# Layer 2 attention and the turning of the tokens put into one stage of a graph-and-experts kernel

### What does this kernel compute?

```python
def reference(x, src, dst, ...):
    x = x + gnn(_layernorm(x), edge_index, ...)        # two attention layers over a graph
    x = x + ffn(_layernorm(x)[None], ...)[0]           # gated experts, each a causal attention
    return x

# end of gnn, layer 2 (768 columns, one head):
h = gat_conv(h, edge_index, W2, a_src2, a_dst2, b2, 1, OUT_DIM, False)   # softmax-weighted sums + b2
h = layer_norm(h, g2, be2)                                               # (h - mean) * rsqrt(var) * g2 + be2
h = h + (h1 @ Wr2 + br2)

# start of ffn:
gate = softmax(relu(x @ Wg1 + bg1) @ Wg2 + bg2)
qk = x @ Wqk + bqk
ve = x @ Wv[e] + bv[e]                                                   # for each of three experts
```

### What does the change do?

`attend` and `turn_tokens` become one function, `attend_and_turn`. All ten blocks of `h` stay in SBUF and are normalized again where they lie; they are still stored as `x2` for the last stage. The shift row and the skip bias are added to the skip branch in the stage before. The first expert's query weights are loaded and split during the attention, and its key and value weights at the start of `run_experts`. The tensors in SBUF are laid out anew for this, which the excerpt leaves out.

```diff
 # attend_and_project, skip branch of a block (shift_row = shift_2 + b_skip, added up by GpSimd)
             def close_skip(b):
                 dve.wait_ge(skipped, b + 1)
                 dve.wait_ge(res_in[b % 2], 16 * (b // 2 + 1))
-                dve.tensor_tensor(out[b % 2][:, :], ps_s[:, 0:F2], out[b % 2][:, :], ALU.add).then_inc(skip_ready, 1)
+                if b == 0:
+                    dve.wait_ge(row_ready, 1)
+                dve.tensor_tensor(out[b % 2][:, :], ps_s[:, 0:F2], out[b % 2][:, :], ALU.add).then_inc(summed, 1)
+                dve.wait_ge(summed, b + 1)
+                dve.tensor_tensor(out[b % 2][:, :], out[b % 2][:, :], shift_row[:, :], ALU.add).then_inc(skip_ready, 1)
...
-                    pe.wait_ge(skip_ready, b)
+                    pe.wait_ge(summed, b)
...
 # attend -> attend_and_turn
-    STAGES = ("add_bias", "statistics", "center", "scale", "close")
+    STAGES = ("add_bias", "statistics", "center", "close", "recount")
+    EARLY = NB - WIDE
     stage_at = {end_of(b // WIDE) + 4 + b % WIDE * len(STAGES) + i: (stage, b)
-                for b in range(NB) for i, stage in enumerate(STAGES)}
+                for b in range(EARLY) for i, stage in enumerate(STAGES)}
...
+            for b in range(EARLY):                       # GpSimd
+                root_of_result(b)
+                root_of_token(b)
+                if b == 2:
+                    pool.wait_ge(q_high, 1)
+                    pool.tensor_tensor(w_q[1], raw, w_q[0], ALU.subtract)
+            for b in range(EARLY, NB):
+                root_of_result(b)
+            for b in range(EARLY, NB):
+                root_of_token(b)
...
-            def scale(b):
-                dve.wait_ge(gained, b + 1)
-                dve.scalar_tensor_tensor(out=h_of(b), in0=h_of(b), scalar=stats[:, b, 3:4], in1=shift_row,
-                                         op0=ALU.mult, op1=ALU.add).then_inc(scaled, 1)
             def close(b):
-                dve.wait_ge(scaled, b + 1)
+                dve.wait_ge(gained, b + 1)
                 dve.wait_ge(skip_in[b % 2], 16 * (b // 2 + 1))
-                dve.tensor_tensor(h_of(b), h_of(b), skip_t[b % 2][:, :], ALU.add).then_inc(h_ready, 1)
+                dve.scalar_tensor_tensor(out=h[:, b, :], in0=h[:, b, :], scalar=stats[:, b, 3:4],
+                                         in1=skip_t[b % 2][:, :], op0=ALU.mult, op1=ALU.add).then_inc(h_ready, 1)
+            def recount(b):
+                moments(again, b, h_ready, recounted, mean_ready)
...
+            a, z = EARLY, NB - 1                         # VectorE, behind the 50 units
+            invert(ROUNDS - 1)
+            low_token(0)
+            add_bias(a)
+            statistics(a)
+            low_token(1)
+            add_bias(z)
+            statistics(z)
+            low_token(2)
+            center(a)
+            close(a)
+            recount(a)
+            low_token(3)
+            center(z)
+            close(z)
+            recount(z)
+            for b in range(4, NB):
+                low_token(b)
...
+            def shift(b):                                # ScalarE
+                act.wait_ge(scale_ready, b + 1)
+                act.wait_ge(h_out[b], 16)
+                act.activation(h[:, b, :], h[:, b, :], ACT.Identity, scale=again[:, b, 3:4], bias=again[:, b, 5:6]
+                               ).then_inc(xn_ready, 1)
...
+            act.wait_ge(used, UNITS)
+            high_token(0)
+            take(ROUNDS - 1)
+            for b in range(1, NB):
+                high_token(b)
+                if b in (1, 2):
+                    shift(EARLY - 3 + b)
+                if b == 5:
+                    for c in range(EARLY, NB):
+                        shift(c)
...
+            pe.wait_ge(taken, ROUNDS - 1)                # TensorE, behind the 50 units
+            for b in range(6):
+                transposes(b)
+            pe.wait_ge(taken, ROUNDS)
+            pe.wait_ge(gate_split, 1)
+            gate_hidden(0, 4)
+            for b in range(6, NB):
+                transposes(b)
+            gate_hidden(4, 8)
             gate_logits(0, 8, 2)
             gate_hidden(8, NB)
             gate_logits(8, NB, 3)
...
 # run_experts
+            for g in (1, 2):                             # SyncE
+                sp.dma_start(buffers[g % 2], first[g]).then_inc(first_in[g % 2], 16)
...
+            for g in (1, 2):                             # ScalarE
+                act.wait_ge(first_in[g % 2], 16)
+                act.activation(w[0][g][:, :, :], buffers[g % 2], ACT.Copy).then_inc(first_high, 1)
...
+            for g in (1, 2):                             # GpSimd
+                pool.wait_ge(first_high, g)
+                pool.tensor_tensor(w[1][g][:, :, :], buffers[g % 2], w[0][g][:, :, :], ALU.subtract).then_inc(first_split, 1)
...
+                    if i == CT:                          # TensorE, third projection
+                        pe.wait_ge(first_split, 1)
```

More of the change, by code:

```diff
@@ L1301, in places_of_middle, with attend_and_turn @@
     places["lowest"] = sb("lowest_m", [P, NPAD], FP32)
[L1302 to L1318, removed]
+    places["cols"], places["both"] = sb("cols_m", [P, 2, NB], FP32), sb("level_m", [P, 2, NB], FP32)
+    places["level_T"] = sb("level_T_m", [2 * NB, P], FP32)
+    sb("behind_level_T", [P, 80], FP32)
+def attend_and_turn(nc, table, table_in, xl, src_col, levels, bias, gain, eps_half, skip, out, h, ident, xnT, wqk, w_q,
+                    raw, w1, b1, w2, b2, logits):
     F, WIDE = C_IN, 2
@@ L1340, in attend @@
     LAST = max(stage_at)
+    GATE_HIGH, GATE_LOW, Q_HIGH = 20, 22, 24
     with ExitStack() as ctx:
         sb, ps, sem = scope(nc, ctx)
[L1344 to L1355, removed]
-            sem(n + "_a") for n in (
-                "rows_in", "shift_ready", "scored", "exp_ready", "weight_ready", "high_ready", "low_ready", "used",
-                "order_total", "inverse_ready", "taken", "biased", "counted", "averaged", "shifted", "rooted",
-                "gained", "scaled", "h_ready"))
+        rows = sb("rows_a", [P, 2, F], FP32)
@@ new lines, in attend_and_turn @@
+        bias_row, gain_row = rows[:, 0, :], rows[:, 1, :]
+        level = [sb(f"level_a{u}", [P, 2, WIDTH], FP32) for u in range(3)]
+        weight = [sb(f"weight_a{u}", [P, WIDTH], FP32) for u in range(WEIGHTS)]
+        parts = [[sb(f"weight{i}_a{u}", [P, WIDTH], FP32R) for i in (0, 1)] for u in range(PARTS)]
+        inverse = sb("inverse_a", [P, ROUNDS, WIDE], FP32)
+        skip_t = [sb(f"skip_t_a{u}", [P, F], FP32) for u in (0, 1)]
+        stats, again = sb("stats_a", [P, NB, 24], FP32), sb("stats_n", [P, NB, 24], FP32)
@@ new lines, in attend_and_turn @@
+        gate_w1 = sb("gate_w1", [P, KT, P], FP32)
+        gate_parts = [sb(f"gate_w1_{part}", [P, KT, P], FP32R) for part in ("high", "low")]
+        gate_b1 = sb("gate_b1", [GATE, 1], FP32)
+        gate_w2 = sb("gate_w2", [GATE, EXPERTS], FP32)
+        gate_b2 = sb("gate_b2", [P, 1, EXPERTS], FP32)
+        hidden = sb("gate_hidden", [GATE, NPAD], FP32)
+        banks = ps("banks_a", [P, 8 * BANK])
+        sums = [banks[:, u * 4 * BANK:(u + 1) * 4 * BANK].rearrange("p (k i c) -> p k i c", k=WIDE, c=BANK)
+                for u in (0, 1)]
@@ L1381, in load_skip, with store @@
                 sp.dma_start(skip_t[b % 2][:, :], skip[b, :, :]).then_inc(skip_in[b % 2], 16)
+            def store(b):
+                sp.wait_ge(h_ready, b + 1)
+                sp.dma_start(out[b, :, :], h[:, b, :]).then_inc(h_out[b], 16)
             for r in range(3):
                 load_level(r)
-            for i, r in enumerate((bias, gain, shift, skip_bias)):
+            for i, r in enumerate((bias, gain)):
                 sp.dma_start(rows[:, i, :], r.partition_broadcast(P)).then_inc(rows_in, 16)
@@ L1449, in add_bias @@
                 if b == 0:
-                    dve.wait_ge(rows_in, 64)
+                    dve.wait_ge(rows_in, 32)
                 dve.wait_ge(taken, b // WIDE + 1)
-                dve.tensor_tensor(h_of(b), h_of(b), bias_row, ALU.add).then_inc(biased, 1)
-            def statistics(b):
[L1455 to L1460, removed]
+                dve.tensor_tensor(h[:, b, :], h[:, b, :], bias_row, ALU.add).then_inc(biased, 1)
@@ L1462, in center, with moments @@
+            def moments(to, b, ready, count, done):
+                dve.wait_ge(ready, b + 1)
+                for i in (0, 1):
+                    last = dve.bn_stats(to[:, b, 8 + 6 * i:14 + 6 * i], h[:, b, i * PART:(i + 1) * PART])
+                last.then_inc(count, 1)
+                dve.wait_ge(count, b + 1)
+                dve.bn_aggr(to[:, b, 0:2], to[:, b, 8:20]).then_inc(done, 1)
+            def statistics(b):
+                moments(stats, b, biased, counted, averaged)
             def center(b):
@@ L1522, in _, with high_token @@
+            def high_token(b):
+                act.wait_ge(turned, b + 1)
```

(129 more changed lines are left out.)

337 lines of the change are left out of this document (107 added, 230 removed).

### What does the profiler show before the change?

The page is one execution under the profiler, slowest core; times in us unless marked ns, Lnnn a source line. Parts: engine busy times, 40 slices in busy tenths (PEclk is TensorE's granted clock), DMA queues, the critical chain, the costliest instruction groups (busy, mean ns, idle before and its releaser), DMA issues. The chain is left out here.

```text
span 1310.1 us, 17422 instructions
## 1 busy us (share of the span) xinstructions
PE 1167.0 (89%) x6229; PEld 967.4 (74%) x6229; DVE 810.8 (62%) x1722; ACT 469.9 (36%) x853; POOL 183.6 (14%) x261
## 2 busy tenths in 40 slices
PE   2799999955999999999969991789999999999798
PEld 1466667744888888888858881578768867886797
DVE  7999898995899896666566995522321231132243
ACT  3788773212554462011333441511232131214100
POOL 5444451100000000000000012500120021003110
PEclk9799999977999999999979995789999999999899
DMA  4411111416312122222370224220020001000133
GB/s 148 145 61 65 54 60 67 157 48 235 119 67 89 33 84 94 81 71 78 101 238 26 84 80 137 108 61 1 1 73 0 0 24 48 0 0 24 39 118 97
DMA packets 48496, 98.67 MB, mean 75 GB/s; under 512 B 5979, under 2 KB 22975, under 8 KB 48430
## 3 DMA queue, kind: packets, MB, share of 16 engines
q1 hardware_dynamic: 46414, 92.22, 21.5%
q10 hardware_dynamic: 1728, 4.98, 1.0%
q0 software_dynamic: 288, 0.62, 0.2%
HBM read 72.18 MB, written 25.63 MB: 75 GB/s over the span
## 5 line engine op out<-in xcount | busy, mean ns | idle before, releaser
L1073 PE MATMUL banks_m<-xl,weight_m 128*128 128x257 f32 x800 | 178.1, 385 | 12.7 <-DMA xl<-xl_rows 12.3
L1073 PEld LDWEIGHTS banks_m<-xl,weight_m 128*128 128x128 f32 x800 | 152.9, 192 | 37.4 <-issue 12.5
L1543 PE MATMUL sums<-xl,weight_t 128*128 128x512 f32 (+1 forms) x600 | 107.8, 342 | 11.3 <-DVE weight_t L1439 11.3
L1543 PEld LDWEIGHTS sums<-xl,weight_t 128*128 128x128 f32 x600 | 94.1, 192 | 25.1 <-DVE weight_t L1439 11.6
L1007 ACT ACTIVATE weight_m<-weight_m,src_col 128x512 f32<-128x512 f32 (+1 forms) x120 | 77.1, 650 | 84.2 <-DVE weight_m L961 84.0
L961 DVE SCALAR_TENSOR_TENSOR weight_m<-level_m,src_col 128x512 f32<-128x512 f32 (+1 forms) x120 | 78.6, 657 | 20.3 <-PE banks_m L1073 10.7
L727 PE MATMUL banks<-weight_high,xT 128*128 128x512 f32 x240 | 87.9, 420 | 1.4 <-DVE xT L393 1.4
L1574 POOL TENSOR_TENSOR w_expert_low<-w_raw,w_expert_high 128x1536 fp32r<-128x1536 f32 x12 | 41.3, 3441 | 322.1 <-ACT w_expert_high L1569 322.1
L727 PE MATMUL banks<-skips_high,xT 128*128 128x512 f32 x240 | 86.4, 412 | 0.0
L1246 PE MATMUL banks_m<-skips_m,xT_m 128*128 128x512 f32 (+1 forms) x480 | 86.2, 338 | 0.0
L429 DVE TENSOR_SCALAR key_hot<-key_ids,key 128x360 bf16<-128x360 f16 x316 | 83.9, 327 | 0.3 <-DVE key L529 0.3
(11 more groups left out here) (262 smaller groups left out, 2422.8 us busy)
## 6 DMA issues: line engine op xcount, KB each, us to landing
xl_rows<-xl_t SPq DMA_DIRECT2D x10, 514.0 KB, 3.7
xl<-xl_rows SPq DMA_DIRECT2D x4, 1285.0 KB, 10.1
skip<-out_p SPq DMA_DIRECT2D x10, 512.0 KB, 2.9
skip_t_m<-skip SPq DMA_DIRECT2D x10, 512.0 KB, 3.3
w_raw<-in_L_ffn_Wqk SPq DMA_DIRECT2D x6, 768.0 KB, 6.3
level_m<-levels SPq DMA_DIRECT2D x16, 256.0 KB, 3.5
xt<-in_x SPq DMA_DIRECT2D x10, 384.0 KB, 4.3
out_m<-in_x SPq DMA_DIRECT2D x10, 384.0 KB, 3.0
```

Of the source, the lines that this page charges most:

```text
L1073: last = pe.matmul(sums[r % 2][:, k, 0:HID + 1], weight[n % WEIGHTS][:, k * P:(k + 1) * P], xl[:, head, s, :], start=(s == 0), stop=(s == ...
L1543: last = pe.matmul(sums[r % 2][:, k, bank, 0:columns], of[:, k * P:(k + 1) * P], to[:, s, at:at + columns], start=(s == 0 and i == 0), sto ...
```

### How fast was the old version?

| | before |
|---|---|
| median of 3 runs | 1310.09 us (1309.3 to 1310.39) |
| the profiled execution: its own time, its span | 1311.91 us, 1310.1 us |
| TensorE matmul busy, share of the span | 1167.0 us, 89% |
| VectorE busy | 810.8 us, 62% |
| ScalarE busy | 469.9 us, 36% |
| GpSimd busy | 183.6 us, 14% |
| attention matmuls of layer 2 (L1543), 600 | 107.8 us |
| granted TensorE clock, mean of the span | 0.948 |

### What was predicted before the run?

The prediction took the bound to be TensorE while attention runs and a serial tail behind it. It summed 1310.1 - 24.5 + 2 + 0.5 = 1288 us, between 1281 and 1295 us.

### What happened to the run time?

The kernel now needs 1.5% less time.

| | before | changed |
|---|---|---|
| median | 1309.69 us of 4 runs (1308.46 to 1310.39) | 1290.12 us of 4 runs (1289.21 to 1290.62) |
| ratio, 95% interval | | 0.9851 (0.9834 to 0.9868) |
| the profiled execution: its own time, its span | 1311.91 us, 1310.1 us | 1290.21 us, 1287.9 us |
| TensorE matmul busy | 1167.0 us | 1166.5 us |
| VectorE, ScalarE, GpSimd busy | 810.8, 469.9, 183.6 us | 813.4, 469.7, 190.4 us |

The work is the same; 22.2 us of the span, 19.6 us of the median, are gone (the profiled execution of before took 2.2 us more than its median). The timeline of the changed kernel answers to the earlier trace rows (columns: start, duration, instruction, idle before it and releaser). L1664 are the transposes, L1570 is the addition of the gate's bias, L1870 is the experts' first projection.

The account below looks back on a forecast made before the run.

Parts of the forecast that it names:

- The gap of 26.1 us is removed, turning takes about 39.5 us as before: Behind attention: transposes follow the last attention matmul, removing nearly all 26.10 us idle; the 39.5 us behind changes little; 24.5 us gained.
- the weight third moved into their stage: Experts' stage: two of three weight thirds move there; splitting ends some 13 us in, third projection needs it over 20 us in.
- Another pass of 0.96 us lies twice on the end of the preceding stage, 2 us: Preceding stage's end: VectorE's shift-row addition delays the last masks' table reads and the stores, costing 2 us.
- Six buffered weights should hide what VectorE gains in work, 0.5 us: Attention: VectorE, 0.48 us spare in 20, gains 0.2 us a block plus a 0.95 us gate pass; mostly hidden, 0.5 us cost.
- The strongest way to the other side: Attention: VectorE falls behind, clock drops from 1.00 to 0.60; 27 us lost, about 1315 us; chance of slower 0.03.

### Why the prediction of 1288 us held, and which of its terms missed

The main cause of the gain is overlap. Before, TensorE stood still for 26.1 us between the last attention matmul and the first transpose. In the changed kernel six blocks have had their second normalization by then, the transposes follow without a gap, and blocks 8 and 9 are normalized while the others are turned. With the second normalization put behind the attention again, but in one stage and without reading x2 back, the kernel took 1305.62 us, against 1290.12 us for the change and 1309.18 us for the kernel before measured beside it, and TensorE idled 15.2 us. The stretch from the end of the attention to the gate's bias splits accordingly: 65.5 us before, 54.9 us (848.4 less 793.5) with one stage but no overlap, 37.8 us with both. About 11 us are the stage boundary with the reading back, about 17 us are overlap, and 7 of these come from the order of the tail: with blocks 8 and 9 finished first and the tokens split last it took 44.6 us, and the kernel 1297.14 us.

Point by point, in the spans (1310.1 to 1287.9 us):

| term | forecast | measured |
|---|---|---|
| end of attention to the experts' first matmul (gap gone, turning about as long) | -24.5 us | -27.1 us (68.9 to 41.8) |
| the preceding stage's end, from the shift row | +2 us | +2.0 us |
| the attention itself | +0.5 us | +4.4 us |
| all else: stages ahead of these, and the experts | 0 | -1.5 us |
| sum | -22 us | -22.2 us |

*The gap of 26.1 us is removed, turning takes about 39.5 us as before.* Right, and the gain was put too low: turning took 37.8 us. Only the passage to the experts grew, from 3.3 to 4.0 us. The experts' third projection never waited for the weight third moved into their stage; the experts took 451.1 us after 451.7.

*Another pass of 0.96 us lies twice on the end of the preceding stage, 2 us.* The size held and the reason did not. On the way to TensorE it lies there once, for 1.0 us: from VectorE's last sum of the skip branch to the store of the levels it takes 2.3 us with the pass, and 1.4 us with the pass left out and in the kernel before. The table reads for the last masks did start later behind it, but TensorE's wait for the last mask was 0.71 us with it and 0.64 us without. About 0.5 us is the longer passage between the stages, and 0.4 us the way up to that sum; the kernel without the pass has both, and their cause stays open. That these made up the second pass of the forecast is luck.

*Six buffered weights should hide what VectorE gains in work, 0.5 us.* This is the step that failed: the attention took 4.4 us more. Two things were missed. First, the cushion is not six units. From 680 to 745 us VectorE had begun 29 low parts, and TensorE 338 matmuls, 12 to a unit or 28.2 units; it stopped after 348, which is 29 units. The stretch first for VectorE's line of the low parts, then for TensorE's line of the attention:

```profile
680.00:745.00 65.00, 12.18 (x29) 0.94 0.27 88
...
680.00:745.00 65.00, 62.13 (x338) 54.26 (x339) 0.94 0.27 88
```

VectorE is less than one unit ahead, and at 19.6 us of 20 busy it builds up no more. Counted from the end of a low part to TensorE's start on that unit, it is up to 9.5 us ahead in the first round. The pass over the gate's weights behind the 22nd unit helps to bring this down to 0.7 to 0.9 us, where the kernel before, without that pass, kept 1.7 to 2.1.

Second, I counted VectorE's own new work and left out what GpSimd would do to it. Its pass over the query weights, moved into the attention by the change, held VectorE's low part for 3.68 us instead of 0.42; TensorE starved 2.22 us and then lost another 1.7 us, as the last 252 matmuls took 46.13 us after 44.47 before: together close to 4 us. Of the 1.7 us, 0.9 is the half clock behind the gap, for where the clock stayed at 1.00 these matmuls took 45.21 us; the other 0.7 us was lost there too, with VectorE no more than 0.4 us ahead for most of the way. The remaining 0.5 us of the 4.4 lies at the start, where the clock rose to 1.00 5.4 us behind the first matmul, after 4.3 us before.

With that one instruction moved behind the attention the stretch fell from 112.1 to 108.5 us and the kernel to 1284.79 us, from 1290.12 us (1287.80 us when measured again); with it executed twice a second gap of 1.97 us came and the kernel took 3.1 us more than the changed one beside it. The second statistics and the pass over the gate's weights, which I did count, are worth at most the 0.7 us that remained without the stall, so that part of the term was sized rightly. But they narrowed VectorE's lead, so that less of the stall could be absorbed; how much less was not tried.

The kernel before had the sign of it. Its timeline: while GpSimd added up the shift row in 2.35 us from 687.47 us on, a VectorE instruction with two inputs in SBUF took 2.07 us.

```profile
687.47 2.35 POOL L1405 TENSOR_TENSOR rows<-rows 128x768 f32<-128x768 f32 x1 [80.66 <-DMA rows<-in_L_gnn_br]
...
688.03 2.07 DVE L1422 SCALAR_TENSOR_TENSOR weight_t<-level_t,src_col 128x256 f32<-128x256 f32 x1
```

Not every VectorE instruction is held. In the turning stage of before two GpSimd passes of the same kind ran from 838.21 us for 6.93 us, and VectorE's low part, which has one input in PSUM, took its usual 0.96 us inside them:

```profile
838.21 6.93 POOL L1574 TENSOR_TENSOR w_expert_low<-w_raw,w_expert_high 128x1536 fp32r<-128x1536 f32 x2
...
839.99 0.96 DVE L1654 TENSOR_TENSOR xnT_low<-ps_t_n,xnT_high 128x768 fp32r<-128x768 f32 x1 [3.17 <-ACT xnT_high L1724]
841.61 0.96 DVE L1654 TENSOR_TENSOR xnT_low<-ps_t_n,xnT_high 128x768 fp32r<-128x768 f32 x1 [0.66 <-ACT xnT_high L1724]
```

The Trainium skill, "GPSIMD Engine Reference", section "Specifications", names this: the SBUF interfaces are shared with VectorE, with contention for VectorE instructions "in a 2-port perf mode or with two SBUF inputs". The traces agree, with 3.68 us against 0.42 for two SBUF inputs and 0.96 us unchanged for one. By that rule the pass belongs where VectorE reads PSUM, as in the kernel before, or where it has nothing to do: moved into the tail, the pass ran from 811.03 to 814.51 us, and VectorE, idle from 811.33 us on, was waiting for ScalarE until 814.5 us.

*The strongest way to the other side: TensorE starves in short gaps and its clock drops.* It happened once per execution and cost close to 4 us instead of 27: one gap and 3 us at half clock, and from 760 to 780 us the clock was at 1.00 and TensorE busy for 20.00 us.

So the total came out within 2 us because a gain put 2.6 us too low and 1.5 us from elsewhere met a cost put 3.9 us too low. That they cancel is luck. Why the tail was another 2.6 us shorter with the GpSimd pass moved stays open.

### What carries over to other kernels?

When TensorE stands still between two stages, look for blocks that are finished long before, and let their next step run inside the earlier stage; removing the boundary alone gave 11 of 28 us here, the overlap the rest. Before an idle engine is given work in a stage where another is at its limit, ask which instructions would run beside it: one 3.65 us GpSimd pass cost close to 4 us where VectorE read two operands from SBUF, and did not slow it where it read PSUM. Count how far the producer is really ahead before trusting the number of its buffers.

### What was not expected of the hardware?

After the same gap of 2.22 us the granted clock went to half in some executions and not in others. The changed kernel shows 0.50 from 750 to 753 us. The kernel with the tokens taken last, the same up to there, shows 1.00 right behind its gap and on:

```profile
748.00:750.00 2.00, 1.58 (x8) 1.41 (x9) 1.97 (x6) 0.00 (x0) 0.41 (x2) 1.00 0.00 0
```

There the attention stretched over 110.1 us and not 112.1, but only 0.9 us of this lies behind the gap (45.2 us from there to the end, after 46.1). The other 1.1 us lies at the start, where the clock differs as well. The changed kernel, with its first matmul at 682.87 us, then the kernel with the tokens taken last, with its first at 683.38 us:

```profile
686.00:688.00 2.00, 2.00 (x8) 1.71 (x7) 2.00 (x7) 1.44 (x5) 0.00 (x0) 0.50 1.03 402
...
686.00:688.00 2.00, 2.00 (x13) 1.73 (x12) 2.00 (x7) 1.52 (x4) 0.00 (x0) 0.91 1.03 409
```

In the kernel with two passes the clock fell behind the first gap and stayed at 1.00 behind the second. So the 2.22 us are certain, 0.9 us of the half clock behind the gap comes with luck, and another 1 us comes or goes with the moment at which the clock rises behind the start of the attention.
